# Row spectra in half pieces behind the second convolution tap, and image-sum loads moved off ScalarE's queue

## The edit

Late pieces become half pieces (2 channels of the 32 in place of 4), one in every fifth row from row 4 on, behind the second tap. One ScalarE instruction copies both banks of a half piece through a view of two neighbouring slots. ScalarE makes all copies of early pieces; VectorE made a quarter of them. The 16 loads of the mixed modes for the image sums leave ScalarE's queue: GpSimd issues 8, and SyncE 8, ahead of its first row loads. VectorE computes the image sums without copies in between.

```diff
-    PIECE_ROW, PIECE_STEP = 8, 11
+    PIECE_ROW, PIECE_STEP = 4, 5
+        VS_pair = region(128, 32).rearrange("p (x h d) -> p x d h", x=2, d=C)
...
+        def load_modes(eng, h):
+            for ri in range(2):
+                for i in range(BG):
+                    rows = 64 * h + 32 * ri
+                    src = O_dram[2 * (BG * h + i) + ri].rearrange("kx ky d -> ky kx d")
+                    eng.dma_start(O[rows:rows + 32, i].rearrange("p (kx d) -> p kx d", d=C), src).then_inc(o_in[h], 16)
...
         @block.sync
+            load_modes(sp, 1)
             load_chunk(0)
             load_chunk(1)
...
-                if piece is not None and piece[1] == 7:
+                if piece is not None and piece[1] == 15:
                     store_row_spectra(piece[0])
...
         @block.gpsimd
+            pool.wait_ge(o_stored, 128)
+            load_modes(pool, 0)
...
         @block.tensor
...
-                    if m == 0 and piece_at(t) is not None:
+                    if m == 1 and piece_at(t) is not None:
+                        n, k = piece_at(t)
                         wait(pe, out_done, 2 * (t - 1))
-                        row_idft(*piece_at(t), (6, 7))
+                        row_idft(n, 2 * k, 2, (6, 7))
...
         @block.scalar
-            act.wait_ge(o_stored, 128)
-            for h in range(2):
-                for ri in range(2):
-                    for i in range(BG):
...
+            def copy_half_piece(n, k):
+                if k == 0:
+                    for x in range(2):
+                        wait(act, v_stored[v_slot(n, x)], v_saved(n, x) - 16)
+                act.wait_ge(v_done, 8 * EARLY + 16 * (n - EARLY) + k + 1)
+                bank = psum[:, 6 * BANK:8 * BANK].rearrange("p (x d h) -> p x d h", x=2, d=4)[:, :, 0:2]
+                nc.scalar.activation(VS_pair[:, :, 2 * k:2 * k + 2], bank, ACT.Copy).then_inc(v_copied, 1)
...
         @block.vector
-            for n in range(EARLY - 1):
-                for k in (1, 3, 5, 7):
-                    copy_piece(n, k)
...
+            for h in range(2):
+                dve.wait_ge(o_in[h], 16 * B)
+            for i in range(BG):
+                for step in range(4):
+                    ins = image_sums(i, step)
```

More of the change, by code:

```diff
@@ L211, in conv_preact_pair @@
         mix_done, o_copied, o_stored = sem("mix_done"), sem("o_copied"), sem("o_stored")
-        o_in, lv_signed = sem("o_in"), sem("lv_signed")
+        o_in, lv_signed = [sem(f"o_in{h}") for h in range(2)], sem("lv_signed")
         lv_in = [sem(f"lv_in{s}") for s in range(2)]
-        v_done, v_copied_act, v_copied_dve = sem("v_done"), sem("v_copied_act"), sem("v_copied_dve")
+        v_done, v_copied = sem("v_done"), sem("v_copied")
         v_stored = [sem(f"v_stored{s}") for s in range(VSLOTS)]
@@ L253, in v_act, with v_last @@
             if n < EARLY:
[L254 to L258, removed]
+                return 16 * n + 2 * k + 2
+            return 16 * n + k + 1
+        def v_last(n):
+            return 16 * n + 16
         FILLS = [0, 1, 2, 3] + [f % 3 for f in range(2 * EARLY - 4)] + [f % 2 for f in range(2 * (UNITS - EARLY))]
@@ L270, in piece_at @@
             p, rest = divmod(t - PIECE_ROW, PIECE_STEP)
-            if rest == 0 and 0 <= p < 8 * (UNITS - EARLY):
-                return EARLY + p // 8, p % 8
+            if rest == 0 and 0 <= p < 16 * (UNITS - EARLY):
+                return EARLY + p // 16, p % 16
             return None
@@ L318, in store_row_spectra @@
                 for x in range(2):
-                    sp.wait_ge(v_copied_act, v_act(n, 7))
-                    sp.wait_ge(v_copied_dve, v_dve(n, 7))
+                    sp.wait_ge(v_copied, v_last(n))
                     dst = V_dram[VR // VCH * hb:VR // VCH * (hb + 1), :, 2 * pp + x].rearrange("n p m -> p n m")
@@ L489, in _, with row_idft @@
             idft_h = table("idft_h")
-            def row_idft(n, k, banks):
+            def row_idft(n, ch, count, banks):
                 hb, pp = divmod(n, 2)
-                for d in range(4):
+                for d in range(count):
                     for x in range(2):
@@ L498, in row_idft @@
                             ins = nc.tensor.matmul(ps[banks[x]][to:to + 64, VR * d:VR * (d + 1)],
-                                                   LV[rows, 2 * pp + x, :, 4 * k + d],
+                                                   LV[rows, 2 * pp + x, :, ch + d],
                                                    idft_h[rows, VR * hb:VR * (hb + 1)], start=True, stop=True)
@@ L507, in early_unit @@
                     if turn >= 3:
[L508 to L511, removed]
-            for n in range(EARLY - 1):
+                        pe.wait_ge(v_copied, v_act(*divmod(turn - 3, 8)))
+                    row_idft(n, 4 * k, 4, (2 * (turn % 3), 2 * (turn % 3) + 1))
+            for n in range(EARLY - 1 if EARLY > 2 else EARLY):
                 early_unit(n)
@@ L525, in _ @@
                 ins.then_inc(half_summed if h == 0 else sums_done, 1)
-            early_unit(EARLY - 1)
+            if EARLY > 2:
+                early_unit(EARLY - 1)
             idft_w = table("idft_w")
@@ L598, in transpose_r @@
                     if piece_at(t + 1) is not None:
-                        pe.wait_ge(v_copied_act, v_act(*piece_at(t + 1)))
+                        pe.wait_ge(v_copied, v_act(*piece_at(t + 1)))
                 else:
@@ L613, in transpose_r @@
                 last.then_inc(rt_first if g == 0 else rt_done, 1)
-            pe.wait_ge(v_copied_act, v_act(EARLY - 1, 7))
-            pe.wait_ge(v_copied_dve, v_dve(EARLY - 1, 7))
+            pe.wait_ge(v_copied, v_last(EARLY - 1))
             for n in range(Y_AHEAD):
@@ L662, in _ @@
                 nc.scalar.activation(O_part[:, BANK * e:BANK * (e + 1)], ps[e % 4][:, :], ACT.Copy).then_inc(o_copied, 1)
-            act.wait_ge(o_stored, 128)
-            for h in range(2):
-                for ri in range(2):
-                    for i in range(BG):
[L668 to L677, removed]
             for n in range(EARLY):
                 for k in range(8):
+                    act.wait_ge(v_done, 8 * n + k + 1)
                     for x in range(2):
-                        if not (x == 1 and k % 2 == 1):
-                            copy_piece(n, k, x, 2 * ((8 * n + k) % 3) + x)
+                        if k == 0:
+                            wait(act, v_stored[v_slot(n, x)], v_saved(n, x) - 16)
+                        nc.scalar.activation(VS[v_slot(n, x)][:, :, 4 * k:4 * k + 4],
+                                             ps[2 * ((8 * n + k) % 3) + x][:, :].rearrange("p (d h) -> p h d", d=4),
+                                             ACT.Copy).then_inc(v_copied, 1)
+            def copy_half_piece(n, k):
+                if k == 0:
+                    for x in range(2):
+                        wait(act, v_stored[v_slot(n, x)], v_saved(n, x) - 16)
+                act.wait_ge(v_done, 8 * EARLY + 16 * (n - EARLY) + k + 1)
+                bank = psum[:, 6 * BANK:8 * BANK].rearrange("p (x d h) -> p x d h", x=2, d=4)[:, :, 0:2]
+                nc.scalar.activation(VS_pair[:, :, 2 * k:2 * k + 2], bank, ACT.Copy).then_inc(v_copied, 1)
             act.wait_ge(var_ready, 2)
@@ L723, in _ @@
                 if piece_at(t) is not None:
-                    for x in range(2):
-                        copy_piece(*piece_at(t), x, 6 + x)
+                    copy_half_piece(*piece_at(t))
                 relu(t, 1)
@@ L856, in image_sums @@
                 return nc.vector.tensor_reduce(R2[:, cs], pr, AX.X, ALU.add)
[L858 to L865, removed]
             sign_pairs(0)
             sign_pairs(1)
-            step = 0
-            for n in range(EARLY - 1):
-                for k in (1, 3, 5, 7):
-                    copy_piece(n, k)
[L873 to L885, removed]
+            for h in range(2):
[3 more added lines that the diff above has]
+                    ins = image_sums(i, step)
+                    if i == BG - 1 and step == 3:
+                        ins.then_inc(sums_ready, 1)
+                    else:
+                        link(ins)
             dve.wait_ge(sums_done, 3)
@@ L891, in _ @@
             variance(small[:, 10, :], small[:, 7, :], small[:, 12, :], small[:, 8, :], small[:, 4, :])
-            for k in (5, 7):
-                copy_piece(EARLY - 1, k)
             dve.wait_ge(root_done, 2)
```

## The program it belongs to

```python
# layer 0: group norm, then a spectral convolution on the lowest 32 x 32 modes
xf = jnp.fft.rfft2(_gn(x), axes=(1, 2))
out_low = jnp.einsum('bxyc,xycd->bxyd', xf[:, :32, :32, :], W)
x = x + jnp.fft.irfft2(pad(out_low), s=(512, 512), axes=(1, 2))
# layer 1: group norm, then a recurrence over the 512 image rows (5-tap convolution along a row)
def step(carry, row):
    r = jax.nn.relu(conv_row(row + carry) + b)
    return (r, r)
x = x + scan(step, zeros, rows_of(_gn(x)))
```

## Baseline

| what | value |
|---|---|
| median of three runs | 3443.91 us (3438.91 to 3451.39) |
| profiled execution: its time, its span | 3439.27 us, 3437.5 us |
| busy in the span: TensorE, VectorE, ScalarE | 94%, 73%, 58% |
| TensorE busy between 1200 and 1800 us | 592.95 of 600 us |
| DMA share between 1200 and 1800 us | 0.84 at 237 GB/s |
| first convolution of the recurrence | at 909.67 us |
| convolution of a plain row, 24 matmuls in three taps (2.58 / 3 each) | 2.58 us, 0.86 us a tap |
| from convolution to convolution, plain rows (1342.62 to 1347.36 us) | 4.74 us |
| the same across a row with a piece (1336.72 to 1342.62 us) | 5.90 us |

### Its profile

How to read it: one execution, slowest core, us unless ns; L and a number is a source line. 1 busy time by engine, 2 the same in 40 slices (tenths; PEclk the granted TensorE clock), 3 DMA queues, 4 the chain that set the end, 5 groups by cost and what they waited for, 6 DMA issues and landing times.

```text
span 3437.5 us, 104674 instructions
## 1 busy us (share of the span) xinstructions
PE 3225.1 (94%) x43798; PEld 1675.1 (49%) x43798; DVE 2497.2 (73%) x4717; ACT 2000.6 (58%) x3972; POOL 48.7 (1%) x92
## 2 busy tenths in 40 slices
PE   6999999953799999999999999999999999999998
PEld 2333333333455555555555555555555555555555
DVE  4666566612678877888887878778888788888887
ACT  5666666612366665666665666656666566666665
POOL 1000000000000000000000000000000000000000
PEclk9999999966799999999999999999999999999999
DMA  9999999838778878888888888898888988888886
GB/s 404 419 405 406 409 409 407 341 58 176 233 219 231 228 219 252 249 230 233 226 253 242 230 228 233 237 253 229 235 227 236 266 230 237 237 234 225 238 241 180
DMA packets 1209310, 897.42 MB, mean 261 GB/s; under 512 B 81936, under 2 KB 1165328, under 8 KB 1175952
## 3 DMA queue, kind: packets, MB, share of 16 engines
q1 hardware_dynamic: 1186832, 884.35, 83.9%
q10 hardware_dynamic: 18896, 2.62, 0.6%
q0 software_dynamic: 3120, 3.76, 0.4%
HBM read 584.43 MB, written 306.18 MB: 259 GB/s over the span
## 4 chain that ended last, share of the span: by engine, by line
PE 86%; DMA 8%; DVE 2%; issue 2%; ACTq 1%; SPq 1%; ACT 0%; DVEq 0%
PE ps L585 38%; PE ps L544 15%; PE ps L611 9%; PE ps L411 9%; DMA arena<-in_x_dram 7%; PE ps L564 7%; PE ps L434 2%; PE ps L498 2%; ACTq L670 1%; PE ps L422 1%; PE ps L484 1%; SPq L287 1%; DVE arena L854 0%; DMA modes_out<-arena 0%; DVE arena L850 0%
## 5 line engine op out<-in xcount | busy, mean ns | idle before, releaser
L585 PE MATMUL ps<-arena,conv_w 64*64 64x512 f32 x12288 | 1439.7, 591 | 9.3 <-issue 9.3
L694 ACT ACTIVATE arena<-ps,bias 128x512 f32<-128x512 f32 x1024 | 703.0, 688 | 935.2 <-PE ps L585 876.2
L933 DVE SCALAR_TENSOR_TENSOR arena<-ps,neg_bias,arena 128x512 f32<-128x512 f32 x1022 | 767.2, 751 | 467.1 <-PE ps L585 412.6
L585 PEld LDWEIGHTS ps<-arena,conv_w 64*64 64x64 f32 x12288 | 508.9, 133 | 603.9 <-issue 541.7
L945 DVE TENSOR_TENSOR arena<-ps,arena 128x512 f32<-128x512 f32 x1024 | 655.3, 682 | 15.4 <-PE ps L611 15.3
L544 PE MATMUL ps<-arena,tables 64*64 64x256 f32 x8192 | 568.2, 392 | 19.0 <-DVE arena L923 17.0
L648 ACT ACTIVATE arena<-arena 128x512 f32<-128x512 f32 x640 | 408.8, 645 | 248.0 <-DMA arena<-in_x_dram 248.0
L611 PEld LDWEIGHTS ps<-tables,arena 64*128 64x128 f32 x8192 | 336.8, 138 | 424.7 <-issue 424.5
L411 PE MATMUL ps<-arena,tables 128*64 128x512 f32 x2048 | 487.7, 615 | 54.1 <-DMA arena<-in_x_dram 53.9
L711 ACT ACTIVATE arena<-ps,norm 128x256 f32<-128x256 f32 x1024 | 492.4, 568 | 2.8 <-PE ps L564 2.8
L611 PE MATMUL ps<-tables,arena 64*128 64x64 f32 x8192 | 450.7, 229 | 7.5 <-issue 5.5
(11 more groups left out here) (68 smaller groups left out, 849.3 us busy)
## 6 DMA issues: line engine op xcount, KB each, us to landing
arena<-in_x_dram SPq DMA_DIRECT2D x256, 1024.0 KB, 16.1
arena<-in_x_dram SPq DMA_DIRECT2D x512, 512.0 KB, 6.6
out_dram<-arena SPq DMA_DIRECT2D x256, 512.0 KB, 6.3
out_dram<-arena SPq DMA_DIRECT2D x512, 256.0 KB, 4.0
row_spectra<-arena SPq DMA_DIRECT2D x16, 2048.0 KB, 13.2
arena<-row_spectra SPq DMA_DIRECT2D x64, 512.0 KB, 3.9
arena<-in_L_conv_W_dram SPq DMA_DIRECT2D x128, 32.0 KB, 2.0
arena<-modes_out SPq DMA_DIRECT2D x32, 128.0 KB, 8.8
```

Of the source, the lines that this page charges most:

```text
L585: last = nc.tensor.matmul(ps[4 + g][to:to + 64, :], conv[rows, m, :], moving(g, m)[rows], start=(m == 0), stop=(m == 2))
L694: nc.scalar.activation(r[g][t % 2], ps[4 + g][:, :], ACT.Relu, bias=bias[:, 0:1]).then_inc(r_done, 1)
L933: nc.vector.scalar_tensor_tensor(u[g][:, :, :, 1:P + 1], ps[4 + g][:, :].rearrange("p (a q j) -> p a q j", a=2, q=2), neg_bias[:, 0:1], gx ...
```

## Expected

TensorE was taken to set the end, busy 593 of 600 us in the row recurrence, with the chain of waits through its convolution. Terms -2 + 14 - 8 = +4 us gave 3448 us, between 3431 and 3467.

## On the chip

Run time went up by 1.2%.

The changed kernel took 3485.55 us (median of four runs, 3476.39 to 3493.57) against 3445.31 us before (3438.91 to 3451.39): ratio 1.0116, 95% interval 1.0084 to 1.0148, slower by 40 us. Its profiled execution is its fastest run, 3476.39 us, 37.1 us above that of before.

The account below looks back on a forecast made before the run.

Parts of the forecast that it names:

- -2 us for the pieces: Recurrence: moving the pieces uncovers next to nothing, and one copy of 512 columns should just fit beside the third tap; -2 us.
- +14 us for the unit ends: Ends of late units: the next unit's first copy wants its slots before the stores are down; +14 us over three ends.
- -8 us for the earlier start: Ahead of the recurrence: image-sum loads leave ScalarE's queue, copies start some 20 us sooner, stores queue behind SyncE's loads; -8 us.
- ScalarE then waits 4 to 6 us ... at three unit ends: Late unit ends: ScalarE's first copy waits for slot stores, TensorE's next transpose with it; +14 us in all.
- the 30 of the forecast: Late unit end: both slot stores down about 30 us after the unit's last piece row began.
- allowance of 3 us for slip: Late unit end: perhaps 3 us added to the about 22 us after which the new first copy wants the slots.
- the rival: Half-piece copy: scattered writes take 1.09 us, TensorE waits 0.35 us in 64 rows, about 3470 us; slower overall 0.35.
- 64 half pieces against 32 pieces: Recurrence rows: 64 halves at 0.58 us cost what 32 pieces cost at 1.16 us.

## Afterwards

### Why the prediction was wrong

**The forecast.** No change to speak of was forecast, 3448 us within 3431 to 3467, as the sum of -2 us for the pieces, +14 us for the unit ends and -8 us for the earlier start. The measured time was 3485.55 us against 3445.31 us, 1.0116 of before.

**The main cause: the rows at which late units end and begin.** (A unit is the part of the row spectra that fills two slots and is stored at its end; in the recurrence there are four.) With the half pieces of the changed kernel left as they are, behind the second tap and with the slow copy, and only the units moved to begin at rows 10, 98, 186 and 274, the kernel took 1.0013 of before (0.9996 to 1.0031) instead of 1.0116. So the rows alone are worth about 1.0%, some 35 us of the 40. In the traces the 12 rows behind the four unit ends lost 44.6 us in the changed kernel, 24.4 us with the rows moved, and 19.4 us before. The two profiled executions, 3476.39 and 3459.2 us, differ by only 17 us. The rest of the 35 us is that the first lies 9 us under its kernel's median, and that the kernel before, to which the ratios go, was 9 us slower beside the moved rows (3453.94 against 3445.31 us). Where the 9 us of the median are lost, no trace shows.

As a ladder of ratios to before: 0.998 with the early part alone, 0.9989 with half pieces behind the first tap at the moved rows, 1.0013 behind the second tap, 1.0116 at the rows of the change.

**The step that failed: "ScalarE then waits 4 to 6 us ... at three unit ends".** The mechanism was forecast, that the next unit wants its slots before the last stores have landed. The term of +14 us was mis-sized: it measured +25 us in the traces (+18 at three ends, +7 at the fourth, against the same ends before), and some 35 us by the run in which only the rows were moved. It went wrong at two places.
- The stores were put at 14 us after the unit's last row began, as before the change. They went out after 20.7 us, because units now end in rows 79, 159, 239 and 319, and the turn of SyncE's loop that stores them first has to issue a load of row spectra whose buffer was not yet free, a wait of 6.4 us. At the first end the slots were free 36 us after that row began and not the 30 of the forecast, and the later issue makes up all of it. ScalarE stood idle 10.4 us for them and TensorE up to 9.5 us, at three ends, and the granted clock was at its lower level (1.2 GHz) for 10.2 us at each. The forecast also counted four rows from the start of the unit's last row to that of the next unit's first, where five lie (24.8 us measured); by luck its allowance of 3 us for slip made up for most of that. The Trainium skill ("DMA: Bandwidth & Descriptors", section "Anatomy of one DMA — SWDGE (gpsimd) path") says that a wait on a semaphore is made by the issuing sequencer ahead of dispatch, not by the DMA engines. SyncE's queue, which that section on GpSimd's path does not single out, agrees: from 1312.05 us, the end of its last issue, until the load at 1318.47 us it issued nothing.
- The fourth end was counted as free, since no unit follows. It lost 12.0 us, against 4.9 us before: behind the late 4 MB the next loads of `x` came 5.1 us late for VectorE and the stores of the output 4.0 us, and one row took 13.27 us. With 11 rows between units, but the first end still in row 79, that end lost 12.8 us with no copy waiting, and the other three 5.5 to 7.6 us. That run took 1.0065 of before. So distance alone was not enough where the end stayed in such a turn. Moving the units by two rows at five rows' distance did not help either (1.0109): SyncE was still behind, the first end's stores went out 16.4 us after the row, and each end lost 9.3 to 10.9 us. Five rows' distance with a turn that is not held back at all was not tried, so what distance and turn each give stays open.

**The copy: wrong in size, and the rival named it.** The half pieces were put at -2 us in all, since one copy of 512 elements was taken to be 0.60 us, so that it fits beside the third tap. It took 1.05 us, and TensorE waited about 0.5 us for it in 61 rows. The forecast named this as its rival, with 22 us for it. Its cause is the order of the elements: with the channels innermost, so that two neighbours are written after each other and not single elements 128 bytes apart, the same copy took 0.617 us. The Trainium skill ("SBUF — State Buffer", section "Door 1: The DMA port swizzle") says that SBUF has lines of 16 bytes, and that full bandwidth needs at least two accesses to a line one after the other. The two durations agree with it.

But these waits are worth far less than they show. With the units at the moved rows, half pieces behind the first tap, where two taps hide the slow copy, took 0.9989 of before, and behind the second tap 1.0013: about 8 us, with intervals that overlap a little, for 32.3 us of waits. With the fast copy behind the second tap it was 1.0024, no better than with the slow one; at the changed kernel's own rows the fast copy left the time at 1.0115. What takes their place are scattered stalls of TensorE: what the recurrence took over plain rows, piece work (the usual excess of rows with a piece) and unit ends came to 26, 27, 27 and 41 us in the four kernels in which TensorE waits for the slow copy, the changed one among them, and to 36 to 58 us in the six in which it does not.

A third to a half of these stalls look like waits for instructions: gaps of TensorE for which the profile names no releaser ("issue"), 12 to 30 us in a run. Of 181 such gaps over 0.35 us in the ten traces, from row 13 on and outside the unit ends and the last rows, 176 end 1.2 to 1.7 us after a 16 KB block of the instruction queue (q8) had landed. With such blocks 8.3 us apart, chance would put about 6% of them there. That the gaps are waits for these blocks is read from the records; no run took the loads away. Where the rest of the stalls comes from was not traced. Why they become fewer when TensorE waits for the copy stays open.

**The earlier start: right.** 8 us were forecast from the loads leaving ScalarE's queue. The first convolution starts at 899.35 us and not at 909.67, and with the whole early part alone (loads, copies and image sums) the kernel took 0.998 of before (0.9964 to 0.9997), 7 us less. What each of its edits gave was not separated.

**64 half pieces against 32 pieces: nearly right.** They were to cost the same. With no copy to wait for, a half piece costs 0.65 us over a plain row and not 0.58, 41 us for 64 against 37 us for 32 pieces at 1.16 us.

### What to carry to other kernels

When the rows of a periodic job are moved, lay the new period against every other period in the same queue. Here the job's end fell into the turn in which the issuing engine already waits for a buffer, and 4 MB of stores then went out late and ahead of loads that were needed soon. A wait that the trace shows on the busiest engine is not what its removal gives: of 32 us, about 8 came back when the half pieces moved to another tap, and none when the copy was made faster. When a change carries several edits, time each alone, since the one that paid (0.998) was hidden here by the one that lost.

### What the runs showed of the hardware

- A ScalarE copy of 128 x 512 float32 from PSUM took 1.05 us when it wrote single elements 128 bytes apart, and 0.617 us when it wrote pairs, though it then read single elements 512 bytes apart and not neighbours.
- TensorE stalls of 0.4 to 4.0 us for which the profile shows no releaser end 1.2 to 1.7 us after a 16 KB block of instructions landed (176 of 181).
- To issue two stores of 2 MB in the recurrence took SyncE 4.20 us (changed kernel, second and fourth unit end) to 9.44 us (units two rows later, third end), and it issued nothing else in that time.
